# Grouping the attention products, moving the row sends behind them, and other routing blocks, in a fused attention and mixture-of-experts kernel

## The diff under test

The product for the values follows the one for the sums directly; GpSimd's sends of a step wait once, for the end of that step's value product, instead of up to four milestones within the step; tiles are sent by another schedule; ScalarE works out `GUESS` ahead of the copy of `X2T`; and the routing blocks are 2, 3, 3, 3, 2, 1, 1, 1 batches instead of 3, 4, 3, 2, 1, 1, 1, 1.

```diff
-BLOCKS = [(0, 3), (3, 4), (7, 3), (10, 2), (12, 1), (13, 1), (14, 1), (15, 1)]
+BLOCKS = [(0, 2), (2, 3), (5, 3), (8, 3), (11, 2), (13, 1), (14, 1), (15, 1)]
 ROUTED = {first + n + 2: m for m, (first, n) in enumerate(BLOCKS)}
-SENDS = {6: 2, 7: 2, 8: 1, 9: 1, 10: 3, 11: 3, 12: 2, 13: 3, 14: 3, 15: 3, 16: 3, 17: 2, 18: 2, 19: 2}
+SENDS = {5: 2, 6: 2, 8: 2, 9: 2, 10: 2, 11: 2, 12: 2, 13: 2, 14: 3, 15: 3, 16: 2, 17: 4, 18: 2, 19: 2}
...
-            def milestone(off, n):
-
-                if off >= B:
-                    return
-                if n == 2:
-                    pool.wait_ge(m_ready, 4 * off + 3)
-                elif n == 3:
-                    pool.wait_ge(at_ready, off)
-                elif n == 4:
-                    pool.wait_ge(x1_ready, off)
-                elif n == 5 and off + 1 < B:
-                    pool.wait_ge(m_ready, 4 * off + 5)
-
-            def send(tile, off, n):
+            def send(tile):
 
                 for k in range(TOPK):
-                    milestone(off, n + k)
                     nc.gpsimd.indirect_dma_start(
...
                 first = sum(n for at, n in SENDS.items() if at < off)
+                if off in SENDS and off <= B:
+                    pool.wait_ge(pv_full, off)
                 for tile in range(first, first + SENDS.get(off, 0)):
...
-                    send(tile, off, TOPK * (tile - first))
+                    send(tile)
...
                     nc.scalar.activation(LOGD[:], DEN_PS[:, 0:LQ], ACT.Ln).then_inc(logd_ready, 1)
+                if has(it, off, -1):
+                    act.wait_ge(logd_ready, i)
+                    nc.scalar.activation(GUESS[:], LOGD[:], ACT.Exp, scale=-1.0).then_inc(guess_ready, 1)
                 if has(it, off, -2):
                     act.wait_ge(tx2_full, i - 1)
                     nc.scalar.copy(X2T[u][:], M1[:, 0:LQ]).then_inc(x2t_ready, 1)
-                if has(it, off, -1):
-                    act.wait_ge(logd_ready, i)
-                    nc.scalar.activation(GUESS[:], LOGD[:], ACT.Exp, scale=-1.0).then_inc(guess_ready, 1)
...
                     values(it, off, 1).then_inc(den_full, 1)
+                    if i == 1:
+                        pe.wait_ge(v_used, 4)
+                    values(it, off, 0).then_inc(pv_full, 1)
                 if has(it, off, 0):
                     row_scores(it, off, 3)
...
-                if has(it, off, -1):
-                    if i == 1:
-                        pe.wait_ge(v_used, 4)
-                    values(it, off, 0).then_inc(pv_full, 1)
                 if has(it, off, 0):
                     pe.wait_ge(m_ready, 4 * i + 4)
```

## What the kernel has to compute

```python
x = x + xattn(layernorm(x), ctx, mask, Wq, Wk, Wv, Wo)
def xattn(H, T, mask, Wq, Wk, Wv, Wo):       # 16 heads of 8
    q, k, v = H @ Wq * 8 ** -0.5, T @ Wk, T @ Wv
    attn = softmax(q . k + (1 - mask) * finfo.min)
    return (attn . v) @ Wo
x = x + moe(layernorm(x), gate_w, wi_gate, wi_up, wo)
def moe(x, ...):
    top_k_probs, top_k_idx = top_k(softmax(x @ gate_w.T), 2)   # then normalised
    for k in range(2):
        pos = cumsum(onehot(top_k_idx[:, k])) - 1   # slot in the expert
        valid = pos < capacity                      # 640
        disp[eid, pos] += x                         # the sends
        expert_out = (silu(disp @ wi_gate.T) * (disp @ wi_up.T)) @ wo.T
        out += valid * top_k_probs[:, k] * expert_out[eid, pos]
```

## Where the time went without the edit

| | |
|---|---|
| time, median of 3 | 434.94 us (434.85 to 440.39) |
| profiled execution, own time | 439.3 us |
| span of its profile | 437.4 us |
| TensorE busy | 367.1 us (84%) |
| VectorE busy | 244.4 us (56%) |
| GpSimd busy | 248.1 us (57%) |
| ScalarE busy | 171.7 us (39%) |
| sends (L439), 64 of them | 63.8 us, 996 ns each |
| chain that ended last | PE 62%, DVE 18%, POOL 6%, issue 6% |

### Profiler output for the unedited kernel

One profiled execution on the slowest core, in us unless ns is written; L12 is line 12 of the kernel. 1 busy time (PEld: TensorE's weight loads), 2 busy tenths in 40 slices (PEclk: granted clock), 3 DMA queues, 4 the chain that ended last, 5 costly groups with the idle time before them and its releaser, 6 DMA issues.

```text
span 437.4 us, 7641 instructions
## 1 busy us (share of the span) xinstructions
PE 367.1 (84%) x2628; PEld 307.0 (70%) x2628; DVE 244.4 (56%) x805; ACT 171.7 (39%) x342; POOL 248.1 (57%) x202
## 2 busy tenths in 40 slices
PE   0777899989898798655769999999999999999960
PEld 0466567766666576324559999998999999898950
DVE  4947778977987778727013544535443444525420
ACT  2435556766656556423022333314333233323200
POOL 9515220045336546755600786878787786868484
PEclk9967879999999999965959999999999999999995
DMA  8996011122222211211140282625446282724242
GB/s 252 271 309 225 4 29 22 38 42 55 50 48 70 56 53 58 67 43 38 49 124 1 25 171 18 150 34 85 106 36 159 24 169 18 156 27 38 19 36 24
DMA packets 41954, 34.98 MB, mean 80 GB/s; under 512 B 9137, under 2 KB 38321, under 8 KB 41777
## 3 DMA queue, kind: packets, MB, share of 16 engines
q1 hardware_dynamic: 27952, 24.78, 20.3%
q0 software_dynamic: 13568, 9.58, 15.9%
q10 hardware_dynamic: 400, 0.20, 0.2%
HBM read 21.64 MB, written 17.73 MB: 90 GB/s over the span
## 4 chain that ended last, share of the span: by engine, by line
PE 62%; DVE 18%; POOL 6%; issue 6%; another core or an unknown queue 2%; DMA 2%; ACT 2%; POOLq 0%; DVEq 0%; SPq 0%
PE bank L823 16%; PE bank L629 9%; PE bank L630 8%; PE bank L631 8%; PE bank L706 6%; PE bank L672 3%; DVE mneg L924 3%; POOL slots L439 3%; PE bank L658 3%; POOL out L488 3%; PE bank L793 2%; PE bank L696 1%; DVE ys L1122 1%; PE bank L685 1%
## 5 line engine op out<-in xcount | busy, mean ns | idle before, releaser
L488 POOL DMA_INDIRECT out<-ys,idx x80 | 124.7, 1559 | 69.6 <-DVE ys L1122 44.2
L1138 DVE TENSOR_TENSOR h<-sg,bank 128x384 f32<-128x384 f32 (+1 forms) x96 | 57.3, 597 | 87.8 <-PE bank L631 84.6
L616 ACT ACTIVATE sg<-bank 128x384 f32<-128x384 f32 (+1 forms) x96 | 50.6, 527 | 110.9 <-PE bank L631 107.1
L439 POOL DMA_INDIRECT slots<-rall,slot x64 | 63.8, 996 | 30.1 <-issue 14.8
L823 PE MATMUL bank<-w_raw,h 128*128 128x128 f32 x640 | 76.1, 276 | 1.9 <-DVE h L1138 0.9
L823 PEld LDWEIGHTS bank<-w_raw,h 128*128 128x128 f32 x640 | 74.3, 192 | 3.9 <-DVE h L1138 3.9
L629 PE MATMUL bank<-ex_hi,w_hi 128*128 128x384 f32 (+1 forms) x192 | 71.8, 374 | 0.9 <-DVE ex_lo L1103 0.9
L630 PE MATMUL bank<-ex_hi,w_lo 128*128 128x384 f32 (+1 forms) x192 | 69.6, 362 | 0.0
L631 PE MATMUL bank<-ex_lo,w_hi 128*128 128x384 f32 (+1 forms) x192 | 69.4, 361 | 0.0
L924 DVE TENSOR_REDUCE mneg<-bank 128x8 f32<-128x512 f32 x64 | 43.2, 686 | 6.5 <-PE bank L658 3.6
L420 POOL TENSOR_TENSOR rstd<-ve,half 128x2 f32<-128x2 f32 x16 | 11.4, 714 | 55.3 <-DVE ve L1026 55.2
(11 more groups left out here) (120 smaller groups left out, 551.0 us busy)
## 6 DMA issues: line engine op xcount, KB each, us to landing
slots<-in_empty SPq DMA_DIRECT2D x8, 660.0 KB, 10.4
xl<-slots SPq DMA_DIRECT2D x7, 660.0 KB, 6.5
w_raw<-in_wgu SPq DMA_DIRECT2D x8, 512.0 KB
X<-in_x SPq DMA_DIRECT2D x4, 512.0 KB, 8.0
w_raw<-in_wdn SPq DMA_DIRECT2D x8, 256.0 KB
out<-X SPq DMA_DIRECT2D x16, 128.0 KB
out<-ys,idx POOLq DMA_INDIRECT x80
ks<-kc SPq DMA_DIRECT2D x72, 16.0 KB
```

Source lines behind the costliest of these rows:

```text
L439: nc.gpsimd.indirect_dma_start(out=slots[:, :], out_offset=bass.IndirectOffsetOnAxis(ap=SLOT[:, tile, k:k + 1], axis=0), in_=RALL[:, tile, ...
L488: nc.gpsimd.indirect_dma_start(out=out[:, :], out_offset=bass.IndirectOffsetOnAxis(ap=IDX[v][:, j:j + 1], axis=0), in_=YS[n % 2][:, t, :], ...
L616: nc.scalar.activation(SG[m % 2][:, 0:nt * P], GATE_PS[m % 2][:, 0:nt * P], ACT.Silu).then_inc(sg_ready, 1)
L1138: nc.vector.tensor_tensor(H[n % 2][:, f, 0:nt * P], SG[m % 2][:, 0:nt * P], UP_PS[m % 2][:, 0:nt * P], ALU.mult).then_inc(h_ready, 1)
```

## On the chip

Slower: a run takes 1.3% more time than it did.

The changed kernel took 441.02 us (median of 10 runs, 439.36 to 444.93) against 435.39 us for the kernel before (434.84 to 440.39): a ratio of 1.013, with an interval from 1.009 to 1.017. It is slower by a little over 1%, where a gain of about 4 us had been forecast.

What follows compares the result with a forecast made beforehand. Bounds taken: the batch step, almost all TensorE, and the train of sends left over at the end. Stalls removed 15.8 us, less 8 for the late power and 4 for the tail, about 4 us gained: 431 us, range 423 to 438.

Steps and rivals of the forecast that it cites:

- The step that failed: Attention steps with sends: moving sends behind the products removes about seven stalls of 1.4 us and one of 6.0, 15.8 us.
- The 8 us for a late power: GpSimd's power, with the row normalisation, comes 0.9 us late in eight steps, 3.4 in two; put at 8 us lost.
- The order: TensorE in a batch step: putting sums and values together delays the last row scores by 1 us, mostly hidden.
- The tail: After the last power: sixteen sends instead of twelve, 5.1 us more, partly repaid by sooner routing; 4 us net lost.
- The strongest other side: Stalls follow the sends to their new place, and with the longer tail 445 us; slower had a chance of 0.07.

Runs made afterwards that it cites:

- the order alone: Kernel before with only the value product directly behind the sum product and GUESS earlier, sends as before: 452.75 us, ratio 1.031.
- the sends alone: Changed kernel with value product and GUESS put back where they were before, sends, schedule and blocks as changed: 453.76 us, ratio 1.037.

## Afterwards

### Why the prediction was wrong

**The cause of the loss.** While a run of sends goes out, the signals by which TensorE tells that a product is done come late, and VectorE and ScalarE wait for them, whichever product it is. In steps 5 to 15, the eleven in which sends run beside attention, 41 of 150 such signals came more than 0.3 us late in the kernel before, up to 4.4 us, and 25 of 126 in the changed kernel, up to 2.2; with all sends taken out of attention, none of 192 and 195 came more than 0.05 us late. Moved behind the value product, the sends no longer delay that product's signal, but those of the scores at the beginning of the next step, where TensorE soon has nothing else to do. The eleven steps took 107.6 and 112.3 us in two traces of the changed kernel, against 105.4 in the one trace of the kernel before; with the sends taken out they took 92.8 and 91.9. So the stalls moved and did not go. That they cost rather more in the new place goes in part with the clock: the mean granted TensorE clock of these steps was 0.95 and 0.94, against 0.98 before. In the first trace TensorE's busy time grew (89.3 to 91.9 us) and its idle time did not; in the second its idle time grew as well (16.1 to 19.8 us). The removal of the 6 us stall in the last batch's step was a real gain, but the longer train of sends at the end took it back (4.6 to 5.9 us against 5.1). How the 5.6 us between the medians divide among late signals, clock and order is not shown.

**The step that failed** was "The change moves the sends behind the products: about 7 x 1.4 + 6.0 = 15.8 us of stalls can go". Of it the 6.0 came: step 16 went from 14.3 to 9.6 and 8.4 us. The 9.8 us of the other steps did not. That something of TensorE's waits until the run of sends has drained was read rightly; the forecast then took it for a collision of the sends with one product, since it showed there. Without sends the kernel before needed 91.9 us for those steps, so its sends had cost 13.5 us in all; the changed kernel's cost 14.8 and 19.5 us (107.6 and 112.3 less 92.8). The product of 2.40 us was not slow itself. Its sixteen matmuls went at their usual pace (1.07 us by the timeline, as in an undisturbed step) and its signal came 1.4 us after them, together with those of the three products behind it; VectorE's `at` waited for it for 1.26 us. So a piece of the chain runs up to a product's signal, and what is behind the product in TensorE's queue when the sends run is hit as well.

**The 8 us for a late power** on GpSimd were mis-sized, and for a wrong reason. The list of waits of the changed kernel between 60 and 220 us (us in total, times, longest):

```profile
DVE rall L1030 <- POOL rstd L420: 3.0, 2, 1.8
```

Only twice, in the steps behind six sends, did VectorE wait for the power, 3.0 us in all. Behind most runs of four sends GpSimd sat idle again before the power, by 0.8 to 3.3 us, since VectorE, held up itself, came late with the variances.

**The order** was to be mostly hidden. With all sends taken out of attention, steps 3 to 15 took 109.7 us in the new order and blocks and 107.9 in the old: 1.9 us, small but not nothing, and a third of the loss by the medians. The whole times of these two, one run each, were 5.3 us apart; most of the other 3.4 us stand ahead of step 3 and in step 16, and whether the order has a part in them is open. Before, an undisturbed step took 7.9 us; now the last row maximum comes later, and the output projection waits about 0.2 us for VectorE in most steps.

**The tail** was right in mechanism: sixteen sends instead of twelve after the last power, 21.1 us instead of 16.0. The forecast of 4 us net was 1 us short. Letting the four sends of step 16 go earlier didn't shorten the tail (21.05 us), because the last train starts when VectorE has its variances, and step 16 itself grew to 12.6 us. That kernel took 450.6 us against 445.1, but by the traces more than half of that stands in earlier steps with the same instructions.

**The strongest other side** that was named, the stalls following the sends to their new place with 445 us, is what happened, at 441 us in one measurement and 445 us on another chip; it was given too little weight. The old trace spoke for it: its stalls had in common that they ended with a run of sends and that a signal of TensorE's came late, while the instruction that waited was now VectorE's `at`, now a row maximum, now ScalarE's logarithm.

**What stays open** is how a run of sends delays TensorE's signals, and whether the product's last write or only its signal is late. The release follows the end of a run of sends by 0 to 1.4 us: at 118.06 after 118.03 and at 137.05 after 135.90 in the changed kernel, at 94.72 after 93.87 with the order alone, at 128.82 after 127.41 with the sends alone. The Trainium skill, page "SBUF — State Buffer", section "SBUF: two separate sides", names the port that GpSimd shares with VectorE as a place of contention, and has TensorE and ScalarE wait for nobody there. The trace speaks against that as the answer: in the stall that ended at 137 ScalarE's exponential (137.09) was held as VectorE was (137.05), both by signals of TensorE's, while VectorE's statistics, which need no product, ran beside the sends in their usual time (0.48 us at 116.67, 0.49 without sends). No run here separates the sends' descriptors from their data.

### What to carry to other kernels

Before moving work away from the place where a stall shows, take it out altogether in one run: the length of the stage without it (here 92 us against 105) tells what it costs now, and thus what a move can bring at best. Look up which signal ended a wait, and when the work behind that signal was issued: here the engine that seemed held was waiting for another. When two pieces of an arrangement have been fitted to each other, as order and sends here, measure them apart and together: each alone cost 3% and more, both together 1%.

### What the runs showed of the hardware

While GpSimd's indirect sends of 128 rows went out, signals of TensorE's came up to 4.4 us after the end of their product; signals of VectorE, ScalarE and GpSimd did not (0.12 us at most), and without sends TensorE's did not either (0.05 us at most). Several late ones then came together: at 94.84, 94.88, 94.94 and 95.00 in the kernel before, 0.8 to 1.0 us after the run of sends had ended (94.00).

The granted TensorE clock fell to 1.2 GHz after quite short idle stretches: from 89 us on, after a microsecond with 0.20 us of work, with stretches of 0.4 and 0.8 us among the gaps ahead of it. In the same trace it stayed at full speed after 1.9 us in which TensorE began no product (135.8 to 137.7). Over eleven steps, length times mean clock came to 102 to 106 us in six kernels and traces that took 105 to 122 us. The Trainium skill, page "TensorE: Matmul & The Clock Gate", section "Terms", puts the loss at the throttled time times the share of the clock that is missing. Length times clock, worked out from the rows alone, takes just this off the length, and it brings these six to within 4 us of one another; what is left still holds 16 to 25 us in which TensorE idled.

The same instructions in the same steps took 107.6, 112.3 and 117.1 us in three traces of kernels that differ in nothing before step 16. TensorE's idle time makes 4.1 of the 4.7 us between the first two; of the 9.5 us between the first and the last, 5.7 are TensorE's busy time, at a clock of 0.88 instead of 0.95. One trace of such a kernel is a sample and not its time.
